# An attention-and-FFN kernel whose weight rounding moves to GpSimd and whose attention rows are put together earlier

## The edit

- w1 (and three of eight halves of w2) is scaled, clipped and rounded by GpSimd alone, in three passes; VectorE and ScalarE no longer round w1. The rest of w2 is scaled by GpSimd and cut by VectorE as before (`clip_w2`, the former `clip_weight`), at other places in its order.
- The sums of groups 0 and 1 are turned and divided, and `y` of block 0 is made, copied, its largest value and squares taken, within the slots (`TURN_SLOT`, `Y_SLOT`, `Y_MAX_SLOT`), in the `mx` banks; before, this stood between the late rounds. `y` is copied by VectorE (`y_copy`) and no longer by ScalarE; the sums of the last group too (`sums_evac`).
- `values` makes 4 products of 512 columns in every second slot, where it made 4 of 256 columns in every slot.
- The means of the weights are taken two slots earlier; the mask row is spread by a product over 128 rows (127 of them cleared), with 8 and 2 idle products around it for 5 and 5.
- Late: `turn_y`, `turn_inv`, `turn_sums` stand elsewhere; `silu` of block 0 takes two banks at once; `deviations(1)` comes before `squares(0)` on ScalarE.

```diff
...
@@ -62,9 +62,10 @@
 Q_SLOT = {9: 3}
 K_SLOT = {3: 2, 11: 3}
 ROW_SLOT = {TILES * g - 2: g for g in range(1, GROUPS - 1)}
-MEAN_SLOT = {2: 0, 17: 1}
-W1_DVE_SLOT = {16: 1, 18: 3, 20: 5, 21: 7}
-W1_ACT_SLOT = {15: 0, 17: 2, 19: 4, 21: 6}
+MEAN_SLOT = {0: 0, 15: 1}
+TURN_SLOT = {12: 0, 18: 1}
+Y_SLOT = {19: 0}
+Y_MAX_SLOT = 20
 W2_ACT_SLOT = {1: 0, 3: 1, 5: 2, 9: 3, 11: 4, 13: 5}
 W2_DVE_SLOT = {8: 6, 12: 7}
...
@@ -75,7 +76,7 @@
     uses += [("max", m) for m in range(TILES, LEAD)]
     for b in range(SLOTS):
         uses.append(("max", b + LEAD))
-        for slots, name in ((K_SLOT, "k"), (ROW_SLOT, "row"), (MEAN_SLOT, "mean")):
+        for slots, name in ((K_SLOT, "k"), (ROW_SLOT, "row"), (MEAN_SLOT, "mean"), (TURN_SLOT, "turn"), (Y_SLOT, "y")):
             if b in slots:
                 uses.append((name, slots[b]))
...
+
+W2_POOL = 3
 TQ = 4
-WARM = 5
...
@@ -171,9 +173,8 @@
         f1_bank = [[pairs[1][:, 0], pairs[1][:, 1], pairs[2][:, 0], pairs[2][:, 1]],
                    [pairs[0][:, 0], pairs[0][:, 1], pairs[1][:, 0], pairs[1][:, 1]]]
         single = ks[:, 2]
-        o_turn = single.rearrange("p (k i d e) -> p k i d e", k=TT, i=GH, d=DH)
         y_rows = y_quant_turn = single
-        inv_turn = [bank[0:NPROD, 0:P // 2].bitcast(BF16) for bank in (ks[:, 1], mx[:, first_free + 1])]
+        inv_turn = [bank[0:NPROD, 0:P // 2].bitcast(BF16) for bank in (single, pv)]
         prod = [pv[:], single]
 
...
-                def values(r, part):
+                def values(r):
 
                     g, kt = r // TT, r % TT
-                    cols = slice(T // 2 * part, T // 2 * (part + 1))
-                    if kt == 0 and part == 0:
+                    if kt == 0:
                         ge(pe, o_evac, g)
                         if g == 0:
                             pe.wait_ge(ks_read, KEY_USES.index(("v", 1)) + 1)
-                    if part == 0:
-                        wait_exps(pe, r)
+                    wait_exps(pe, r)
                     for j in range(GH):
-                        mm = pe.matmul(pv[LANE * j:LANE * (j + 1), cols], vone[:, kt, GH * g + j].rearrange("p d e -> p (d e)"),
-                                       probs[:, r % ROUNDS, j, cols], start=(kt == part == 0), stop=(kt == TT - 1 and part == 1))
-                    if part:
-                        mm.then_inc(pv_done, 1)
+                        mm = pe.matmul(pv[LANE * j:LANE * (j + 1)], vone[:, kt, GH * g + j].rearrange("p d e -> p (d e)"),
+                                       probs[:, r % ROUNDS, j], start=(kt == 0), stop=(kt == TT - 1))
...
 
                 def turn_sums(g):
 
                     pe.wait_ge(o_evac, g + 1)
-                    if g == 0:
+                    if g < 2:
+                        n, bank = max_use("turn", g)
+                        pe.wait_ge(mx_read, n - 1)
+                        turned = mx[:, bank]
+                    else:
+                        pe.wait_ge(*((inv_back, 1), (o_divided, 1))[g - 2])
+                        turned = single
+                    for k in range(TT):
+                        mm = pe.transpose(turned[:, P * k:P * (k + 1)], o_sums[:, g, P * k:P * (k + 1)], ident[:])
+                    mm.then_inc(mx_ready if g < 2 else o_turned, 1)
+
+                def make_y(t):
+
+                    rows = y_rows
+                    if t:
+                        pe.wait_ge(o_divided, 2)
+                    else:
+                        n, bank = max_use("y", 0)
+                        pe.wait_ge(mx_read, max_use("turn", 1)[0] + 1)
+                        pe.wait_ge(mx_read, n - 1)
+                        rows = mx[:, bank]
+                    for k in range(TT):
+                        mm = pe.transpose(rows[:, P * k:P * (k + 1)], y_turned_back[:, k], ident[:])
+                    mm.then_inc(y_made if t else mx_ready, 1)
+
+                def turn_y(t):
+
+                    pe.wait_ge(y_q, t + 1)
...
@@ -433,18 +441,16 @@
                     pe.wait_ge(inv_ready, t + 1)
                     if t == 0:
                         pe.wait_ge(ident_step, 3)
-                    pe.wait_ge(pair_read, (2 * len(LATE) - 2, 2 * len(LATE))[t])
+                    pe.wait_ge(*((y_back, 1), (o_evac, GROUPS))[t])
...
                 def first_product(t, c):
 
                     pe.wait_ge(y_back, t + 1)
-                    pe.wait_ge(inv_back, t + 1)
                     if t == 0:
                         if c == 0:
-                            pe.wait_ge(w1_ready_act, WCH)
-                            pe.wait_ge(w1_ready_dve, WCH)
-                            pe.wait_ge(b1_spread, 16 * NPROD)
+                            pe.wait_ge(w_ready[0], 2 * WCH * PIECES)
+                            pe.wait_ge(pair_read, 2 * len(LATE) - 2)
                         if c == 2:
                             pe.wait_ge(pair_read, 2 * len(LATE) - 1)
                     else:
@@ -454,6 +460,9 @@
                             pe.wait_ge(silu_done, 2)
                     for q in range(TT):
                         pe.matmul(f1_bank[t][c], y_t[:, t, q], w1q[q][:, 512 * c:512 * (c + 1)], start=(q == 0), stop=False)
+                    if c == 0:
+                        pe.wait_ge(inv_back, t + 1)
+                        pe.wait_ge(b1_spread, 16 * NPROD)
                     pe.matmul(f1_bank[t][c], inv_rows[:, t], b1_rows[:, 512 * c:512 * (c + 1)],
...
@@ -488,11 +498,11 @@
 
 
                 pe.wait_ge(zeros_ready, 1)
-                idle(ks[:, 2], WARM)
+                idle(ks[:, 2], WARM[0])
                 pe.wait_ge(ones_ready, 1)
                 pe.wait_ge(mask_loaded, 16)
-                pe.matmul(pv[:], ones[0:1], mask_row[:], start=True, stop=True).then_inc(mask_spread, 1)
-                idle(ks[:, 2], WARM)
+                pe.matmul(pv[:], ones[:], mask_rows[:], start=True, stop=True).then_inc(mask_spread, 1)
+                idle(ks[:, 2], WARM[1])
 
                 for c in range(CT):
...
@@ -522,8 +532,8 @@
                 for b in range(SLOTS):
                     max_burst(b + LEAD)
                     key_burst(b)
-                    if b >= 2:
-                        values(b // 2 - 1, b % 2)
+                    if b >= 2 and b % 2:
+                        values(b // 2 - 1)
                     if b in Q_SLOT:
                         project_q(Q_SLOT[b], 0, 1)
                     if b in K_SLOT:
...
                         row_out(ROW_SLOT[b])
                     if b in MEAN_SLOT:
                         mean_weight(MEAN_SLOT[b])
+                    if b in TURN_SLOT:
+                        turn_sums(TURN_SLOT[b])
+                    if b in Y_SLOT:
+                        make_y(Y_SLOT[b])
                 for r in LATE:
                     key_round(r)
                     if r == GROUPS * TT - TT - 1:
                         last_row_out()
-                    if r == GROUPS * TT - TT:
-                        turn_sums(0)
-                    if r == GROUPS * TT - TT + 1:
-                        make_y(0)
-                    if r == GROUPS * TT - 1:
+                    if r == GROUPS * TT - 3:
+                        turn_y(0)
+                    if r == GROUPS * TT - 2:
                         turn_inv(0)
-                    values(r - 1, 0)
-                    values(r - 1, 1)
-                    if r == GROUPS * TT - TT:
-                        turn_sums(1)
-                    if r == GROUPS * TT - TT + 2:
-                        turn_y(0)
-                turn_sums(2)
+                    values(r - 1)
+                    if r == GROUPS * TT - 2:
+                        turn_sums(2)
                 first_product(0, 0)
                 first_product(0, 1)
-                for part in range(2):
-                    values(GROUPS * TT - 1, part)
+                values(GROUPS * TT - 1)
                 first_product(0, 2)
+                turn_sums(GROUPS - 1)
                 first_product(0, 3)
-                turn_sums(GROUPS - 1)
                 make_y(1)
+                pe.wait_ge(pair_read, 2 * len(LATE))
                 idle(pairs[0][:, 0], 4)
                 turn_y(1)
...
@@ -591,6 +599,7 @@
                     dve.wait_ge(dve_step, steps[0])
 
                 dve.memset(zeros[:], 0.0).then_inc(zeros_ready, 1)
+                dve.memset(mask_rows[:], 0.0).then_inc(mask_cleared, 1)
                 dve.memset(max_cols[:].rearrange("p a b c -> p (a b c)"), 0.0).then_inc(cols_cleared, 1)
 
...
@@ -761,21 +797,21 @@
                         abs_sum(W2_DVE_SLOT[b])
                     if b == 14:
                         split_b1()
-                    if b in W1_DVE_SLOT:
-                        clip_weight(0, W1_DVE_SLOT[b])
+                    if b in TURN_SLOT:
+                        divide(TURN_SLOT[b])
+                    if b in Y_SLOT:
+                        y_copy(0)
+                    if b == Y_MAX_SLOT:
+                        largest(0)
+                y_variance(0)
```

(163 more changed lines are left out.)

31 lines of the change are left out of this document (9 added, 22 removed).

## The computation

```python
def cond(x, mask, Wq, Wk, Wv, b):            # x [8, 256, 512], mask [8, 512], 16 heads of 16
    proj = lambda W: jnp.einsum('oc,bct->bto', W, x).reshape(B, T, H, Dh).transpose(0, 2, 1, 3)
    Q, K, V = proj(Wq), proj(Wk), proj(Wv)
    att = jnp.einsum('bhqd,bhkd->bhqk', Q, K) * (1.0 / math.sqrt(Dh)) + b[0]
    m = mask[:, None, None, :]
    att = jax.nn.softmax(att * m + (1.0 - m) * NEG_INF, axis=-1)
    y = jnp.einsum('bhqk,bhkd->bhqd', att, V)
    return y.transpose(0, 2, 1, 3).reshape(B, T, C).transpose(0, 2, 1)      # [8, 256, 512]

def bitlinear158(x, w, b):
    x = x * jax.lax.rsqrt(jnp.mean(x * x, axis=-1, keepdims=True) + 1e-5)
    s = 127.0 / jnp.clip(jnp.max(jnp.abs(x), axis=-1, keepdims=True), 1e-05)
    xq = jnp.clip(jnp.round(x * s), -128.0, 127.0) / s
    sw = 1.0 / jnp.clip(jnp.mean(jnp.abs(w)), 1e-5)
    wq = jnp.clip(jnp.round(w * sw), -1.0, 1.0) / sw
    return jnp.einsum('bsd,od->bso', xq, wq) + b

def ffn(x, w1, b1, ln_g, ln_b, w2, b2):      # w1 [2048, 512], w2 [512, 2048]
    h = jax.nn.gelu(jax.nn.silu(bitlinear158(x, w1, b1)), approximate=False)
    return bitlinear158(layer_norm(h, ln_g, ln_b), w2, b2)

out = x + ffn(cond(x, ...), ...)
```

## The kernel as it stood

| | |
|---|---|
| time, median of 3 runs | 146.75 us (146.74 to 146.78) |
| the profiled execution's own time, its span on the slowest core | 146.9 us, 144.8 us |
| busy: PE, DVE, ACT, POOL | 123.7, 95.4, 88.8, 41.1 us |
| first projection, first slot, end of slot 21 on PE, first product with w1, end of its last product | 7.53, 31.95, 79.6, 96.30, 115.2 us |
| DVE `max_cols` reduce, x32 | 1221 ns each |
| ACT `exp` of [128, 512], x44; of [128, 1024] late | 597 ns; 1.01 to 1.03 us |
| POOL scaling pass over [128, 512], x32 | 767 ns each |
| chain that ended last, shares | PE 58%, DVE 22%, ACT 9%, issue 6%, POOL 3% |

### Its profile

How to read it: one execution, slowest core, us unless ns; L and a number is a source line. 1 busy time by engine, 2 the same in 40 slices (tenths; PEclk the granted TensorE clock), 3 DMA queues, 4 the chain that set the end, 5 groups by cost and what they waited for, 6 DMA issues and landing times.

```text
span 144.8 us, 2069 instructions; the slowest of 8 cores (143.4 to 144.8 us)
## 1 busy us (share of the span) xinstructions
PE 123.7 (85%) x761; PEld 49.0 (34%) x761; DVE 95.4 (66%) x149; ACT 88.8 (61%) x146; POOL 41.1 (28%) x63
## 2 busy tenths in 40 slices
PE   6999999999999999999899899599729806688891
PEld 2243443434323332333332353233413202144450
DVE  4112669767658766399979968754169799559912
ACT  0031479618748549486879867676492999838130
POOL 8000000000699300150089970100010500698000
PEclk9999999999999999999999999999999965899999
DMA  5699999999786000000000000000000000000011
GB/s 134 166 323 313 304 329 325 326 275 288 174 302 226 5 0 0 0 0 7 0 0 0 5 6 1 0 5 0 0 0 0 0 2 0 2 0 0 5 72 72
DMA packets 4796, 13.28 MB, mean 92 GB/s; under 512 B 673, under 2 KB 689, under 8 KB 4018
## 3 DMA queue, kind: packets, MB, share of 16 engines
q1 hardware_dynamic: 4640, 13.14, 28.9%
q10 hardware_dynamic: 146, 0.00, 0.1%
HBM read 12.59 MB, written 0.52 MB: 91 GB/s over the span
## 4 chain that ended last, share of the span: by engine, by line
PE 58%; DVE 22%; ACT 9%; issue 6%; POOL 3%; DVEq 0%; ACTq 0%; POOLq 0%
PE mx L323 15%; DVE max_cols L627 8%; PE mx L297 6%; PE pv L399 6%; PE ks L285 5%; PE ks L487 3%; PE ks L335 3%; PE mx L456 3%; PE ks L480 2%; DVE k_rows L802 2%; PE ks L456 2%; PE ks L309 2%; PE ks L414 2%; DVE raw L670 2%; DVE hstat L808 2%
## 5 line engine op out<-in xcount | busy, mean ns | idle before, releaser
L627 DVE TENSOR_REDUCE max_cols<-mx 128x2 f32<-128x1024 f32 x32 | 38.5, 1221 | 12.4 <-PE mx L323 12.2
L1054 POOL TENSOR_SCALAR raw<-raw,wstat 128x512 f32<-128x512 f32 x32 | 23.9, 767 | 43.2 <-DVE wstat L658 43.2
L323 PE MATMUL mx<-k_rows,q_rows 32*128 32x512 f32 x128 | 32.7, 637 | 1.5 <-DVE max_cols L627 1.3
L905 ACT ACTIVATE probs<-ks 128x512 f32<-128x512 f32 x44 | 23.9, 597 | 11.2 <-PE ks L335 11.2
L335 PE MATMUL ks<-q_rows,k_rows 32*128 32x512 f32 x88 | 28.3, 638 | 0.0
L399 PE MATMUL pv<-probs,vone 128*32 128x256 f32 x256 | 19.2, 389 | 0.2 <-ACT o_sums L919 0.2
L487 PE MATMUL ks<-zeros 128*128 128x512 bf16 x31 | 11.6, 522 | 6.8 <-ACT k_rows L981 5.6
L885 ACT ACTIVATE spare<-raw 128x1024 bf16<-128x1024 f32 x14 | 14.6, 1049 | 0.0
L323 PEld LDWEIGHTS mx<-k_rows,q_rows 32*128 32x128 f32 x128 | 9.3, 183 | 14.4 <-issue 8.0
L399 PEld LDWEIGHTS pv<-probs,vone 128*32 128x32 f32 x256 | 5.7, 108 | 18.0 <-issue 10.6
L867 ACT ACTIVATE q_rows<-ks,row_consts 128x512 f32<-128x512 f32 x4 | 2.8, 688 | 13.1 <-PE ks L285 13.1
(11 more groups left out here) (155 smaller groups left out, 186.5 us busy)
## 6 DMA issues: line engine op xcount, KB each, us to landing
raw<-w SPq DMA_DIRECT2D x8, 1024.0 KB, 18.1
wqk_in<-wqk SPq DMA_DIRECT2D x4, 256.0 KB, 9.8
g_all<-ln_g SPq DMA_DIRECT2D x1, 1024.0 KB, 18.0
b_all<-ln_b SPq DMA_DIRECT2D x1, 1024.0 KB, 19.8
xs<-x SPq DMA_DIRECT2D x2, 256.0 KB, 5.4
out<-raw SPq DMA_DIRECT2D x2, 256.0 KB, 2.0
wv_in<-wv SPq DMA_DIRECT2D x1, 256.0 KB, 7.0
b_all<-b SPq DMA_DIRECT2D x1, 256.0 KB, 15.1
```

What stands on the lines that cost most here:

```text
L323: mm = pe.matmul(mx[:, bank + b], q_rows[lane(j), g, P * i:P * (i + 1)], k_rows[lane(j), g], start=True, stop=True)
L627: dve.tensor_reduce(cols, mx[:, bank:bank + 2], AX, ALU.max, negate=True).then_inc(mx_read, 1)
L905: act.activation(probs[:, r % ROUNDS, j], ks[:, bank], ACT.Exp).then_inc(ks_read, 1)
L1054: pool.tensor_scalar(piece(i, n, p), piece(i, n, p), wstat[:, i, 2:3], ROUND, ALU.mult, ALU.add).then_inc(w_scaled[i], 1)
```

## Forecast, written ahead of the run

TensorE was taken to bound the kernel up to the products with w1, then a chain through VectorE, ScalarE and GpSimd. Terms -1.4 +2.4 +0.8 -1.5 -3.1 -0.4 +1.7 gave -1.5 us: 145.2 us, range 142.6 to 147.5 us.

## On the chip

Slower: a run takes 45.3% more time than it did.

The changed kernel takes 213.13 us (212.92 to 213.8, four runs); the kernel before takes 146.75 us. The ratio is 1.453, with a 95% interval of 1.450 to 1.456. The span of the slowest core grows by 66.2 us, from 144.8 to 211.0 us.

A forecast was written before the change was run, and what follows sets the result against it.

The forecast's parts named there:

- the price of GpSimd's passes: Weight rounding on GpSimd: 48 passes over w1 at 0.69 to 0.77 us take 33 to 37 us, ending near 70 us.
- The start, -1.4 us: First projections: without a nearly empty mask product between the idle ones, the clock rises before them, estimate -1.4 us.
- The slots, +2.4 and +0.8 us: Three transposing blocks at 0.8 us each, +2.4 us; 512-column values make a key product wait for an `exp`, net +0.8 us.
- The end of the slots, -1.5 us: VectorE and ScalarE lose w1's rounding, so the slots' end and the last row come sooner: -1.5 us.
- The late rounds, -3.1 us: Before the first w1 product: without three transposing blocks and the quantised y's wait, five rounds at ScalarE's pace remain, -3.1 us.
- Block 1, -0.4 us: Block 1's sums are turned one product sooner, but a cut of w2 precedes the copy of y: -0.4 us.
- the layer norm, +1.7 us: ScalarE's mean wait goes, but two deviations precede squares(0) and wait for a mean; both blocks come later: net +1.7 us.
- the 1.9 us: Layer norm: silu's gain of 1.9 us from ScalarE's removed 2.91 us wait for the mean, before TensorE binds.
- Its own way to the other side: Paired slots lose 0.3 us in ten pairs, the start clock stays, late gain is used up: 147.8 us; chance of slower 0.28.

## Review

### Why the prediction was wrong

The prediction was 145.2 us, with 142.6 to 147.5 us, a small gain on 146.75 us; the measured time is 213.13 us.

**The step that failed: the price of GpSimd's passes.** The prediction took 48 passes over w1 at 0.69 to 0.77 us each, 33 to 37 us in all, and called them in time. That price was read from one group of the kernel before, TENSOR_SCALAR on 128x512, whose operations are multiply and add. The new passes have the same name and shape and other operations: multiply and min 2.00 us, max and add 1.93 us, add alone 1.50 us. Together they take 85.3 us for w1, from 34.75 to 120.05 us, without a gap between them. This is the main cause: with the operations of the three passes replaced by multiply and add (the weights are then not clipped), and nothing else changed, the kernel took 151.6 us, 61.5 us less; with GpSimd's rounding alone (the root of y's variance behind it, as in the changed kernel) put into the kernel before it took 209.66 us, 62.9 us more. Sixteen further GpSimd instructions, in a stretch of the kernel before where GpSimd was idle, gave the same prices. The Trainium skill's "GPSIMD Engine Reference", section "Engine selection", calls a one-input elementwise operation on GpSimd roughly line-rate; the 2.00 us beside 0.69 us for the same tile do not bear that out for every operation, and the measurement decides.

**How 85 us on an engine off the path became 66 us.** The quantised y of block 0 waits for two things from GpSimd: all of w1, ready at 120.05 us, and the root of y's variance, 0.58 us of work, which stood behind 18 pieces of weights in GpSimd's order and came at 130.69 us. TensorE idled 40.16 us; 10.6 us of that are the root's place in the order, and the larger part is the price of w1's passes itself. The cuts of w2, not urgent at all, stood on VectorE ahead of the last sums and waited for GpSimd until 153.99 us; 20.7 us more. With quick passes the same order did no harm to the root: it then waited 8.78 us for VectorE.

**The start, -1.4 us: borne out on most cores, not on the slowest.** The mask product over 128 rows was expected to let the first projections run at the full pace. In the kernel before, the first projection (two records) took 1.51 to 1.92 us on all eight cores. In the changed kernel it took 1.02 us on seven of them, and the first slot began at 28.8 us at the median of the cores against 31.3 us. On the slowest core, on whose rows the account rests, TensorE waited 1.00 us for the mask's transfer, which now starts behind the clearing; the first projection took 1.86 us there, only the second came down (1.91 to 1.02 us), and the first slot began at 31.79 us against 31.95 us. The profile gives a granted clock of 1.00 for the start of both kernels, so that the clock made the pace is not shown.

**The slots, +2.4 and +0.8 us: right way, far too small.** With the weights' rounding put back as before and all else of the change kept, the slots took 54.7 us against 47.7 us, +7.0 us; in the changed kernel itself they took 54.6 us. The cost of the values was put down to the second key product, which waits for an `exp`. That wait is there: a plain pair of slots takes 3.91 us against 3.48 us. But in TensorE's idle time a wait for VectorE's maxima grew more: 4.6 us in these slots against 1.0 us (for an `exp` 0.9 us against none). The prediction had taken the 0.16 us of it behind one transposing block for the price of all. The values in one part, put into the kernel before alone, lengthened the slots by 3.5 us at the full clock and made the kernel 151.55 us, 4.8 us more, the rest at a lower granted clock. With the values in two parts again, the slots lost 2.8 of the 7.0 us. The 4.2 us that stay are the new transposes with their waits, 3.6 us (0.81, 1.00 and 1.83 us for the three blocks), and, about 1 us, longer waits at the moved means; the prediction had 2.4 us for the blocks and nothing for the means.

**The end of the slots, -1.5 us: it came in part, and mostly not from the cause named.** The prediction put it down to w1's rounding leaving VectorE and ScalarE. From the end of the slots to the scores behind the last row TensorE took 2.66 us in the changed kernel (86.41 to 89.07) against 3.75 us (79.61 to 83.36), and 3.04 us with the rounding put back: -1.1 us, of which 0.7 us come with w1's rounding on those engines, too. The slots themselves took the same 54.6 to 54.7 us with w1's rounding on VectorE and ScalarE as without it.

**The late rounds, -3.1 us: right where the weights are ready.** With the rounding put back, the stretch from the last row to the first product with w1 took 9.6 us (88.89 to 98.52) against 12.9 us (83.36 to 96.30): -3.3 us.

**Block 1, -0.4 us, and the layer norm, +1.7 us: together too small by about a microsecond.** With the rounding put back, block 1's y was copied at 8.0 us behind the first product instead of 8.9 us. But the addition of b2 to x had moved to GpSimd's time just then, and a small VectorE instruction beside it took 1.11 instead of 0.22 us. ScalarE still waited 1.72 us for the mean of block 0. It came to block 1's silu 1.6 us sooner (18.25 us behind the first product against 19.84 us), but its second silu then waited 1.46 us for TensorE and stood where it had been (20.83 against 20.84 us), so the 1.9 us did not come. From the first product to the end of the span, the kernel with the rounding put back took 51.0 us (98.52 to 149.5) against 48.5 us (96.30 to 144.8): +2.5 us, where the two terms gave +1.3 us.

In spans of the slowest core, the kernel with the rounding put back differs from the one before by -0.8 us at the start, +7.0 us in the slots, -0.7 us at their end, -3.3 us in the late rounds and +2.5 us behind them: +4.7 us, which is the 4.5 us in time. The direction of the prediction would have been wrong even with quick passes. Its own way to the other side, ten pairs of slots at 0.3 us and no gain at the start, adds up by its terms to 148.9 us (145.25 + 1.4 + 3.0 - 0.8) and not to the 147.8 us it states; and TensorE's share of busy time in the slots before was 97% (46.42 of 47.65 us), not 98%.

### What to carry to other kernels

The name and the shape of an instruction are not its price: before a GpSimd pass is priced from a row, its pair of operations has to be the same as the row's, and where no row has it, a few probes in an idle stretch of the kernel settle it (here eight kinds in one run, with no effect on the time). Work that another engine waits for should not stand behind bulk work that it does not need: here the root behind w2's first part (10.6 us) and the last sums behind a cut of w2 (20.7 us) cost little as long as the bulk ended early, and 31 us when it did not. When two small pieces of work are merged into one, ask what waits the pieces had been filling. And where the metric is the slowest core, look at all cores before a gain is called missing.

### What the runs showed of the hardware

- GpSimd's TENSOR_SCALAR on 128x512 f32 took 0.7 us for multiply and add, 2.0 us for multiply and min, 1.9 to 2.0 us for max and add, and 1.5 us for add alone or min alone. The output's type made no difference. Two passes of multiply and add cost less than one add alone.
- The values in one part of 512 columns (593 ns a record) in place of two of 256 (379 ns a record) take 1.0 us on TensorE; back to back, 16 records of 256 took the same 1.00 us. In the slots of the kernel before, each half took 0.57 us to the next product, 1.14 us for both, so merging saved 0.14 us.
- A VectorE cut of 128x1024 took 5.85 us beside GpSimd's scaling passes in the changed kernel (5.37 or 5.85 to 5.87 us on all eight cores), 0.68 us without them, and 0.68 to 0.92 us beside such passes in the kernel before.
- TensorE's granted clock was 0.50 from 120 to 131 us (the lower level, 1.2 GHz), with TensorE idle since 92.5 us, and the products right behind ran at half pace (the turned y took 1.12 us for four transposes, 0.66 us before). In the kernel before with the values in one part, cores with a granted clock near 0.94 over the span took 2 to 3 us longer than cores near 0.975, with the same instructions.
